# Latent key units spread evenly over the first head group, and the last full pair of output tiles normalised on two engines

### What is the reference?

```python
x = layernorm(x + self_attention(x, W_Q, W_K, W_V, W_O))      # causal, 16 heads x 128
# cross-attention: kv = ctx @ Wkv_expand.T ; k, v = split(kv)
x = layernorm(x + cross_attention(x, ctx, Wq, Wkv_expand, Wout))   # 16 heads x 16
x = layernorm(x + ffn(x, U, V, W1, b1, W2, b2))
# layernorm(x) = (x - mean) / sqrt(var + 1e-5)
```

### What does the change do?

The four latent key pieces go one to each unit of group 0, where units 0 to 3 had two, one, one and none. TensorE's wait for the expansions moves from before group 1 to before its value matmuls. For the last pair of output tiles (4 and 5), ScalarE normalises the first and VectorE the second, just before the single tile 6, and the store of the pair waits for both.

```diff
-            return (range(0, 2), range(2, 3), range(3, 4), range(0))[i]
+            return range(i, i + 1)
...
                 sp.wait_ge(*normalized(8 + j))
+                if j == 2:
+                    sp.wait_ge(ln_second, 1)
                 sp.dma_start(out[t.start * P:t.stop * P].rearrange("(t p) d -> p t d", p=P),
...
                 act.wait_ge(shift_ready, acts_before(n) + 1)
-                for t in tiles_of(n):
+                for t in (tiles_of(n) if n < 10 else tiles_of(n)[:1]):
...
             third_moments(3)
+            dve.wait_ge(rstd_ready, 11)
+            dve.tensor_scalar(acc[:, TILES - 2, :], acc[:, TILES - 2, :], mv[:, TILES - 2, 0:1],
+                              rstd[:, TILES - 2:TILES - 1], ALU.subtract, ALU.mult).then_inc(ln_second, 1)
             normalize(2, 3)
...
                     pe.wait_ge(pad_lo, 1)
+                elif g == 1:
+                    pe.wait_ge(keys_spread, 4 * HG)
                 for j in range(VT):
...
             group(0, first=True)
-            pe.wait_ge(keys_spread, 4 * HG)
             for g in range(1, LAST):
```

More of the change, by code:

```diff
@@ L176, in build @@
             sem("bn_done"), sem("aggr_done"), sem("ve_ready"), sem("rstd_ready"))
-        ln_dve, ln_act = sem("ln_dve"), sem("ln_act")
+        ln_dve, ln_act, ln_second = sem("ln_dve"), sem("ln_act"), sem("ln_second")
         nmean_ready, shift_ready = sem("nmean_ready"), sem("shift_ready")
```

### What does the profiler show before the change?

The page is one execution under the profiler, slowest core; times in us unless marked ns, Lnnn a source line. Parts: engine busy times, 40 slices in busy tenths (PEclk is TensorE's granted clock), DMA queues, the critical chain, the costliest instruction groups (busy, mean ns, idle before and its releaser), DMA issues.

```text
span 284.1 us, 8144 instructions
## 1 busy us (share of the span) xinstructions
PE 274.4 (97%) x3404; PEld 242.5 (85%) x3404; DVE 152.3 (54%) x315; ACT 150.2 (53%) x306; POOL 93.5 (33%) x114
## 2 busy tenths in 40 slices
PE   8899999999999999999999999999999989999992
PEld 4688999889999988999998899998898757889992
DVE  3668677411155441115554011555798999466684
ACT  3583677640267754036775403636569956753343
POOL 7514335610126621022662002412314675521112
PEclk9999999999999999999999999999999999999999
DMA  7823900350000171000024100200000000000012
GB/s 230 231 51 112 332 4 3 131 188 15 0 2 2 33 268 21 14 0 2 2 67 159 23 12 1 76 2 0 5 1 2 2 2 2 2 1 2 0 40 92
DMA packets 9459, 15.17 MB, mean 53 GB/s; under 512 B 3600, under 2 KB 6416, under 8 KB 9424
## 3 DMA queue, kind: packets, MB, share of 16 engines
q1 hardware_dynamic: 9280, 14.53, 15.9%
q10 hardware_dynamic: 144, 0.13, 0.1%
HBM read 12.82 MB, written 0.92 MB: 48 GB/s over the span
## 4 chain that ended last, share of the span: by engine, by line
PE 92%; ACT 2%; DMA 2%; DVE 1%; issue 1%; SPq 0%; POOL 0%; POOLq 0%
PE b_qk L1146 30%; PE b_vo L1146 30%; PE b_st L1220 5%; PE b_z L1237 5%; PE b_st L1146 3%; PE b_st L1204 2%; PE b_z L1459 2%; DMA xraw<-xT 2%; PE b_qk L1417 2%; PE b_z L1253 2%; PE b_st L1428 1%; PE b_vo L1446 1%; PE b_vo L1385 1%; PE b_z L1146 1%; PE b_vo L1488 1%; PE b_qk L1411 1%
## 5 line engine op out<-in xcount | busy, mean ns | idle before, releaser
L511 ACT COPY qkT<-b_qk 128x448 f32<-128x448 f32 x64 | 33.9, 532 | 57.3 <-PE b_qk L1146 55.1
L394 POOL TENSOR_TENSOR w_l<-raw,w_h 128x256 fp32r<-128x256 f32 (+1 forms) x43 | 41.2, 975 | 49.5 <-ACT w_h L497 49.5
L1146 PE MATMUL b_qk<-xt_h,w_h 128*128 128x448 f32 x120 | 44.4, 370 | 0.0
L1146 PE MATMUL b_qk<-xt_l,w_h 128*128 128x448 f32 x120 | 43.6, 363 | 0.0
L1146 PE MATMUL b_qk<-xt_h,w_l 128*128 128x448 f32 x120 | 43.5, 363 | 0.0
L387 POOL TENSOR_TENSOR probs<-probs,rinv 120x448 f32<-120x448 f32 x16 | 15.1, 942 | 60.9 <-DVE rinv L831 60.9
L820 DVE TENSOR_TENSOR probs<-b_st,mask 120x448 f32<-120x448 f32 x16 | 10.0, 624 | 45.5 <-PE b_st L1220 45.5
L850 DVE TENSOR_TENSOR acc<-b_vo,acc 128x512 f32<-128x512 f32 (+1 forms) x16 | 10.0, 625 | 44.4 <-PE b_vo L1146 44.4
L1146 PE MATMUL b_vo<-w_h,z_h 128*128 128x256 f32 x112 | 31.6, 283 | 0.0
L1146 PE MATMUL b_vo<-w_h,z_l 128*128 128x256 f32 x112 | 31.3, 280 | 0.0
L1146 PE MATMUL b_vo<-w_l,z_h 128*128 128x256 f32 x112 | 31.3, 280 | 0.0
(11 more groups left out here) (181 smaller groups left out, 601.1 us busy)
## 6 DMA issues: line engine op xcount, KB each, us to landing
raw<-weights SPq DMA_DIRECT2D x17, 512.0 KB, 4.2
v<-v SPq DMA_DIRECT2D x56, 16.0 KB
acc<-x SPq DMA_DIRECT2D x1, 896.0 KB, 8.0
raw<-weights SPq DMA_DIRECT2D x2, 384.0 KB, 8.0
out<-acc SPq DMA_DIRECT2D x3, 256.0 KB, 2.2
ctx_raw<-ctxT SPq DMA_DIRECT2D x2, 238.0 KB, 8.0
xraw<-xT SPq DMA_DIRECT2D x2, 224.0 KB, 3.2
xraw<-xT SPq DMA_DIRECT2D x1, 448.0 KB, 5.7
```

The costliest lines, as they stand in the source:

```text
L394: pool.tensor_tensor(cols(w_l), cols(raw), cols(w_h).bitcast(F32), ALU.subtract).then_inc(w_lo[m], 1)
L511: act.copy(dst[:, (n // 2) * HALF:(n // 2 + 1) * HALF], b_qk[n % 2][:, 0:HALF]).then_inc(qk_evac, 1)
L1146: last = pe.matmul(out_, a, b, start=(start and n == 0), stop=(stop and n == len(steps) - 1), **kw)
```

### How long did it take before?

| what | before |
|---|---|
| time, median of 3 runs | 285.68 us (285.43 to 286.5) |
| profiled execution: its own time | 285.91 us |
| profiled execution: span | 284.1 us |
| TensorE matmul busy, share of the span | 274.4 us, 97% |
| VectorE, ScalarE, GpSimd busy | 152.3, 150.2, 93.5 us |
| TensorE's share of the chain that ended last | 92% |
| VectorE, four expansions of one pair of keys (from 42.49) | 2.45 us |
| VectorE idle ahead of unit 4's mask (at 53.59) | 3.15 us |
| values of group 1 on TensorE begin | 54.63 us |

### Faster or slower?

New time over old: 0.9963, so close to no change.

| what | before | after |
|---|---|---|
| time, median of 19 runs each | 285.76 us | 284.61 us (284.06 to 286.21) |
| ratio, 95% interval | | 0.9963 [0.9951, 0.9975] |
| profiled execution: its own time | 285.91 us | 285.32 us |
| profiled execution: span | 284.1 us | 283.6 us |
| TensorE matmul busy | 274.4 us | 274.4 us |

The kernel became 0.37% faster, about 1.06 us by the ratio. The two spans alone differ by only 0.5 us, because the profiled execution after the change had a slow opening. The timeline of TensorE in the kernel after shows it: the value matmuls stand still for 0.81 us for ScalarE. The chain of waits that ended last begins with a weight load that took 9.36 us.

What follows compares the result with a forecast made beforehand. TensorE was taken to bound the kernel, busy for 97% of the span and holding 92% of the chain of waits. The sum was 285.68 - 0.6 (keys) - 0.26 (tail) = 284.8 us, range 284.0 to 285.8.

Steps and rivals of the forecast that it cites:

- the terms for keys and tail: Latent keys: about 0.6 us off TensorE's chain (0.95 - 0.60 + 0.27); last output tiles: 0.26 us.
- Unit 0's queries start 0.95 us sooner: Head unit 0: with only one key pair there, the queries start about 0.95 us earlier than 23.86.
- The new pair behind unit 3 costs 0.60 and gives 0.20 to 0.34 back: Behind unit 3: pair takes 0.60 us; queries behind a pair take 4.80, not 5.14, so 0.20 to 0.34 returns.
- The middle of the range, which went into the sum: Keys term: 0.27 us taken as returned by faster query matmuls, from the range 0.20 to 0.34.
- Everything behind is paced by TensorE, so the gain arrives: Behind the latent keys: TensorE paces the rest, so about 0.6 us should arrive at the end.
- VectorE's hole of 3.15 us takes the 2.45 us of expansions: Ahead of the fifth head's mask: four expansions fit; the moved wait is met some 2 us early; neither should bind.
- The tail gains 0.26 us, because the last store no longer queues behind the pair's: Last stores: the last is bound by its own tile, starting at about 281.4 instead of 281.66, 0.26 us.
- The way to a slower time: GpSimd and VectorE's last tile held 0.4 us, expansion behind unit 3 overruns: 286.3 us; slower by over 0.5%, chance 0.04.

### Why was the prediction right, and by how much each term was off?

The main cause of the measured 1.06 us (ratio 0.9963 [0.9951, 0.9975]; 0.9966 [0.995, 0.9982] in a second measurement) is the sum of two pieces, as forecast. The first is that TensorE no longer stands still for an output bank (in PSUM, where its results go) that ScalarE is emptying: in the profiles it came 0.68 us sooner from the first key matmul of group 0 to the values of group 1 (31.44 us instead of 32.12, and 31.43 in a second profile), and 0.54 us of this is that wait. The second is the tail, where the last store no longer queues behind the store of the pair ahead of it: from group 1's values to the end it took 0.4 to 0.5 us less (229.1 and 229.0 instead of 229.5). The forecast sum was 0.86 us less, which is 284.8 us, and the time was 284.61; the terms for keys and tail were each too small, by about 0.08 and 0.14 us.

- **Unit 0's queries start 0.95 us sooner.** Right: 0.94 us. With only the bank of the second key pair changed, so that it no longer waits for ScalarE, the same stretch shrank by 0.54 us and the kernel took 0.9982 [0.997, 0.9993] of the time. So 0.54 of the 0.94 was the wait, and 0.40 the pair itself, which comes back later.
- **The new pair behind unit 3 costs 0.60 and gives 0.20 to 0.34 back.** Right; the upper end held: the queries behind it took 4.80 us, not 5.14. The middle of the range, which went into the sum, was 0.07 us too small. Of the 0.34, 0.20 us is what TensorE pays once for its first full-width matmul behind the narrow 56x64 products (queries straight behind them take 5.00 us in later units), and the key pair now pays it. The Trainium skill, page TensorEngine Tiling (Array Packing), Key Properties, says that a change of tiling mode drains the TensorE. The trace agrees that the first matmul there costs more, 0.40 us where the next took 0.20; that a drain is the reason, no run here shows. The other 0.14 us is open: the queries behind unit 3 took 5.14 or 5.15 us in all four profiles without a pair ahead of them, and never more than 5.00 in later groups. So moving the pair itself cost nothing (0.40 won, 0.60 paid, 0.20 returned), and the 0.68 us are the wait's 0.54 and these 0.14.
- **Everything behind is paced by TensorE, so the gain arrives.** In the traces, yes: with the keys alone moved, the rest of the kernel took 229.6 us both times, against 229.5 before, the same within the 0.1 us to which spans are given. In the times it is not shown for the keys by themselves. With the keys alone the kernel took 0.9997 [0.9986, 1.0009] and, repeated, 0.9984 [0.9967, 1.0002] of the time; the medians were 285.21 us against 285.56, and 285.21 against 285.88. The traces have 0.68 and 0.39 us (0.24% and 0.14%). With the tail alone it took 0.9993 [0.998, 1.0006] of the time, medians 285.14 and 285.56 us. The first keys ratio and the tail's, measured side by side, fall short of the whole; in the repeated measurement the whole change was 0.4 us (medians) to 0.5 us (ratios) ahead of the keys alone, which is what the tail's trace gives. From the first key matmul to the end of the span, the parts' traces have about 0.5 and 0.4 us, the whole 1.1. The first keys measurement misses its own trace, and the reason stays open; one execution with the keys alone had its queries in group 0 at 4.80 us and another at 4.88, 0.3 us in all, and how often either occurs was not measured.
- **VectorE's hole of 3.15 us takes the 2.45 us of expansions.** Right: 1.04 us was left ahead of the mask. Even with two pairs in unit 1 and the mask late, no wait appeared on TensorE. So no trace shows that spreading the expansions evenly paid; but that kernel took 1.0001 [0.9987, 1.0015] of the time and had queries of 4.88 and 4.92 us, which leaves a small effect possible.
- **The tail gains 0.26 us, because the last store no longer queues behind the pair's.** The mechanism is right, the term was mis-sized. The last store started 0.24 us sooner (281.39 instead of 281.63, in executions with the same last normalisation at 280.95). It then also ended 0.3 us sooner after its start, which the sum did not have: in all three profiles with the new order its issue took 0.34 us instead of 0.47 and its landing 1.8 us from the start of the issue instead of 2.1, and the pair's store had left 0.77 us ahead and not 0.4. That this distance is the reason was not tried on its own. On the other side GpSimd's last inverse deviation took 0.65 instead of 0.55 us. Sum: 0.24 + 0.3 - 0.1 = 0.4 us.
- **The way to a slower time**, an overrun expansion and GpSimd held back by 0.4 us: the first did not happen, the second happened with 0.10 us. All three profiles with the new VectorE operation have 0.65 us, all five without it 0.55. The Trainium skill, page SBUF — State Buffer, Who interferes with whom, says that VectorE's `tensor_scalar` can enter a mode that also takes the port pair it shares with GpSimd, and that the one of the two that issued first then keeps the pair for its whole instruction while the other blocks. The trace bears out a delay: the new operation covers the first 0.24 us of the inverse deviation (280.26 to 280.50), but the delay is 0.10, not 0.24. The cause of the 0.10 was not tried on its own.

### What carries over to other kernels?

Filler work on the busiest engine belongs where its output bank is already free: the same two matmuls cost 0.40 us where the bank was free and another 0.54 where it was still being emptied. Behind the narrow products they cost 0.60, but took over 0.20 us that the next matmuls would have paid. At the very end, look at what the last transfer queues behind, not only at when its data is ready; splitting the step before over two engines won 0.4 us, more than the 0.24 of queueing. When the expected gain is a quarter of a per cent and loads of the opening move the run by more than that, count from a row behind the opening, in each trace, to see it at all.

### What did the runs show of the hardware?

The loads of the opening land differently from execution to execution: the first key matmul started between 21.96 and 23.08 us in eight profiles of kernels that don't differ up to there. That is as much as the whole gain. In the profile with 21.96 the two weight loads of 384 KB landed after 7.3 us in the median, in the one with 23.08 after 9.1.

The query matmuls of group 0 took 4.80 us in one profile of a kernel and 4.88 in another of the same kernel, at a granted clock of 1.00 in both, with no wait in the trace. In group 0 the eight profiles have 4.80, 4.88, 4.92, 5.14 and 5.15 us; in later groups they have 4.80 or 5.00 every time. What makes the difference is not known.

The last store, of one tile, issued 0.77 us behind the pair's, landed in 1.8 us from its start; in the kernel before, where it went straight behind the pair's, no store landed in less than 2.1 us. Its issue took 0.34 us in the three profiles with the distance and 0.47 in the five without.
